# A two-stage graph kernel made one program, with a new block order, new instruction orders and interleaved tails

## The diff under test

- Both stages are one block of instructions for each engine, without a barrier. Tiles of the second stage that are written first lie where nothing of the first is read any more; each engine enters the second stage by semaphores of its own, GpSimd when all table rows are stored.
- First stage: each gather also signals `issued` when GpSimd has issued it, and VectorE waits at each pair of tiles until the gather four tiles past it is issued (`follow`). One-hot tiles are made at the head of each step, and the two message parts of a pair back to back. Results to be stored have two buffers.
- End of the first stage: the tails of the last three blocks are interleaved, with semaphores of their own; ScalarE's weight parts start between the last tail steps.
- Second stage: the last, short block comes first, then 0 to 23. VectorE mixes its 12 weight subtractions with the groups of one-hot tiles. ScalarE's output before the split has a buffer for each layer, and the last sum step, the opening of the accumulators and VectorE's splits take other places in the iteration.

```diff
+AHEAD = 4
+ENDING = 3
...
+    def row_free(self, p, k):
+
+        if p == 0:
+            return 0
+        if k < 2:
+            return SUMS * (p - 1) + 2
+        if PAIRS[k][0] + PAIRS[k][1] <= TILES - self.edge:
+            return 0 if p == 1 and k >= LAST_PAIRS else SUMS * (p - 1) + k + 1
+        return 1 if p == 1 else SUMS * p + 1
...
+def block_at(p):
+
+    return BLOCKS - 1 if isinstance(p, int) and p == 0 else p - 1
...
+            a1 = s2("a1", [128, 2, KH, P], F32R)
+            place(raw_base + 8 * 4 * D)
+            w3_high = s2("w3_high", [128, KH, D], F32R)
+            a2 = s2("a2", [128, 2, KH, P], F32R)
+            aF = [s2(f"aF{n}", [128, KH, P], F32) for n in range(2)]
+            zn = s2("zn", [P, H], F32)
+            hT = s2("hT", [128, 2, KD * P], F32R)
+            bias = s2("bias", [P, 2 * H + D], F32)
+            bng, bnb = s2("bng", [P, D], F32), s2("bnb", [P, D], F32)
+            place(msg_base + 8 * 16 * D)
             w2_high = s2("w2_high", [128, KH, H], F32R)
...
+            def store_table(b, par):
+                wait(sp, table_stored, 16 * b)
+                sp.nop(nofuse=True)
+                wait(sp, x1_stored, 16 * b)
+                sp.nop(nofuse=True)
+                after(sp, dd_of, b, TABLE_MADE)
+                sp.nop(nofuse=True)
+                sp.dma_start(rows(table_dram, b), table[par][:, :, :].rearrange("p a d -> p (a d)").bitcast(F32))\
+                  .then_inc(table_stored, 16)
+                sp.dma_start(rows(x1_dram, b), x1[par][:, :]).then_inc(x1_stored, 16)
+
+            def store_hb(b, par):
+                wait(sp, hb_stored, 16 * b)
+                sp.nop(nofuse=True)
+                after(sp, dd_of, b, HB_MADE)
+                sp.nop(nofuse=True)
+                sp.dma_start(rows(hbase_dram, b), hb[par][:, :]).then_inc(hb_stored, 16)
+
+            def store(b, par):
+                store_table(b, par)
+                store_hb(b, par)
...
+                store_table(BLOCKS - 3, 0)
+                load_xr(BLOCKS - 1)
+                store_hb(BLOCKS - 3, 0)
+                store_table(BLOCKS - 2, 1)
+                store_table(BLOCKS - 1, 0)
+                store_hb(BLOCKS - 2, 1)
+                store_hb(BLOCKS - 1, 0)
+                second_near()
...
+            def near_gathers(q):
+
+                for j in range(LAST_TILES if is_last(q) else TILES):
+                    if j % 2 == 0:
+
+                        pool.wait_ge(message, NP * (q - 1) + j // 2 + 1)
+                        pool.nop(nofuse=True)
+                    pool.indirect_dma_start(
+                        out=raw[:, j, :], out_offset=None, in_=x,
+                        in_offset=bass.IndirectOffsetOnAxis(
+                            ap=src_all[:, q * TILES + j:q * TILES + j + 1], axis=0),
+                        engine_sem=issued,
+                    ).then_inc(gathered[j], 16)
...
+                def row_gather(path, p, b, j):
+
+                    if path.row_free(p, j // 2) > 0:
+                        pool.wait_ge(sum_done, path.row_free(p, j // 2))
+                        pool.nop(nofuse=True)
+                    pool.indirect_dma_start(
+                        out=grow[:, j, :].bitcast(F32), out_offset=None, in_=table_dram,
+                        in_offset=bass.IndirectOffsetOnAxis(
+                            ap=src_all[:, b * TILES + j:b * TILES + j + 1], axis=0),
+                    ).then_inc(got[j], 16)
 
                 def near_program(path):
-                    for q in range(BLOCKS):
-                        near_gathers(path, q)
+                    pool.wait_ge(table_stored, 16 * BLOCKS)
+                    pool.wait_ge(edge_dense, BLOCKS)
+                    last = BLOCKS - 1
+                    for j in range(TILES - path.edge, TILES):
+                        row_gather(path, 0, last - 1, j)
+                    for j in range(LAST_TILES):
+                        row_gather(path, 0, last, j)
+                    for p in range(1, BLOCKS):
+                        for j in range(TILES):
+                            row_gather(path, p, block_at(p), j)
...
+                before, last = BLOCKS - 2, BLOCKS - 1
+                near_block(path, before - 1, 0)
+                near_block(path, before, 1)
+                edge_layer(last, LEAD)
+                near_step(path, last, 0, 0)
+                near_step(path, last, 1, 0)
+                products(before - 1, 2 * KD)
+                products(before - 1, 2 * KD + 1)
+                products(before, 0)
+                products(before, 1)
+                turn(before)
+                products(before, 2)
+                products(before, 3)
+                products(before, 2 * KD)
+                products(before, 2 * KD + 1)
+                near_step(path, last, 2, 0)
+                near_step(path, last, 3, 0)
+                products(last, 0)
+                products(last, 1)
+                turn(last)
+                for part in range(KD, 3 * KD):
+                    products(last, part)
+
...
@@ -1280,11 +1073,13 @@
                     if exists(i):
                         layer1(i, 1)
                     for c in steps:
-                        if c >= SPLIT_SUM and not starts(i):
+                        if SPLIT_SUM <= c < LAST_SUM and not starts(i):
                             near_step(path, i + 1, c)
                     if exists(i):
                         turn_z(path, 0, i, 0)
                         turn_z(path, 0, i, 1)
+                    if LAST_SUM in steps and not starts(i):
+                        near_step(path, i + 1, LAST_SUM)
...
+                before, last = BLOCKS - 2, BLOCKS - 1
+                near_block(path, before - 1, 0)
+                near_block(path, before, 1)
+                norm(before - 1)
+                highs(path, last, last, 2)
+                turned(before)
+                deviation(before - 1)
+                highs(path, last, last, 3)
+                table_high(before - 1, 0)
+                leak(before)
+                norm(before)
                 act.wait_ge(w_in, 16 * (KD + KH + 2))
-                for whole, high_part, _ in pieces:
-                    act.activation(high_part, whole, ACT.Copy).then_inc(w_high, 1)
-                act.wait_ge(bias_in, 48)
-                act.wait_ge(banks_written, 1)
-                act.wait_ge(consts2, 96)
-
-                def open_z(layer, b):
-
-                    for n in range(2):
-                        wait(act, zn_ready[layer][n], b)
-                        at = layer * H + n * 512
-                        act.activation(ps_z[layer][:, n, :], bias[:, at:at + 512], ACT.Copy)\
-                           .then_inc(z_open[layer][n], 1)
+                act.wait_ge(edge_net, NP * last + LAST_PAIRS)
+                turned(last)
...
@@ -1410,21 +1326,26 @@
                     if exists(i - 1):
                         deviation(1, i - 1)
                         normalize(1, i - 1)
+                        if exists(i):
+                            open_z(1, i, 0)
                         relu(1, i - 1, 0)
                         relu(1, i - 1, 1)
-                        if exists(i):
-                            open_z(1, i)
                     if exists(i):
                         deviation(0, i)
                         normalize(0, i)
                         relu(0, i, 0)
                         relu(0, i, 1)
+                        if exists(i - 1):
+                            open_z(1, i, 1)
                         if exists(i + 1):
-                            open_z(0, i + 1)
+                            open_z(0, i + 1, 0)
+                            open_z(0, i + 1, 1)
 
                 def near_program(path):
...
-                TAIL_1 = {(8, 0): 1}
-                TAIL_2 = {(1, 1): 2, (1, 2): 3, (3, 0): 4, (3, 1): 5, (3, 2): 6, (4, 2): 7, (5, 0): 8, (5, 2): 9,
-                          (6, 0): 10, (6, 1): 11, (7, 1): 12}
-
-                OH_THIS = {2: 3, 4: 4, 5: 5}
-                OH_NEXT = {6: 0, 7: 1, 8: 2}
-
-                def near_block(path, b, bank):
-                    def fill(s, place):
-                        if exists(b - 1) and (s, place) in TAIL_1:
-                            tail(b - 1, TAIL_1[s, place])
-                        if exists(b - 2) and (s, place) in TAIL_2:
-                            tail(b - 2, TAIL_2[s, place])
-
-                    for s in range(NP):
-                        if s in OH_THIS:
-                            near_oh(path, b, OH_THIS[s])
-                        q, k = (b, s + LEAD) if s + LEAD < NP else (b + 1, s + LEAD - NP)
-                        j0, m = PAIRS[k]
-                        if has_pair(q, k):
-                            dve.wait_ge(high, NP * q + k + 1)
-                            low_neighbour(q, j0)
-                        fill(s, 0)
-                        if has_pair(q, k) and m == 2:
```

(170 more changed lines are left out.)

1196 lines of the change are left out of this document (649 added, 547 removed).

## The computation

```python
def layer_0(x, src, dst, w, W1, b1, W2, b2):            # _L0_gnn_ref
    n = segment_sum(w[:, None] * x[src], dst)
    out = x @ W1.T + b1 + (n + n * x) @ W2.T + b2
    out = where(out >= 0, out, 0.2 * out)
    return out / maximum(norm(out), 1e-12)

def layer_1(x, src, dst, ea, eps, ...):                 # _L1_gnn_ref
    e = relu(ea @ ee_w1 + ee_b1) @ ee_w2 + ee_b2        # 64 -> 256 -> 256, for each edge
    h = (1 + eps) * x + segment_sum(x[src] + e, dst)
    h = relu(_ln(h @ w1 + b1, g1, be1))                 # 256 -> 1024
    h = relu(_ln(h @ w2 + b2, g2, be2))                 # 1024 -> 1024
    return relu(_ln(x + h @ w3 + b3, bn_g, bn_b))       # 1024 -> 256

x = _layernorm(x + layer_0(x, ...))
return _layernorm(x + layer_1(x, ...))
```

## Baseline

| | |
|---|---|
| median of 3 runs | 1268.8 us (1262.19 to 1270.8) |
| profiled execution: its time, its span | 1271.08 us, 1269.2 us |
| granted TensorE clock, mean | 0.954 |
| PE busy | 1135.6 us (89%) |
| DVE busy | 957.1 us (75%) |
| POOL busy | 848.3 us (67%) |
| ACT busy | 637.8 us (50%) |
| gathers of the first stage, L475 | x399, 407.3 us busy, mean 1021 ns |
| gathers of the second stage, L1145 | x416, 420.3 us busy, mean 1010 ns |

### Profiler output for the unedited kernel

The page is one execution under the profiler, slowest core; times in us unless marked ns, Lnnn a source line. Parts: engine busy times, 40 slices in busy tenths (PEclk is TensorE's granted clock), DMA queues, the critical chain, the costliest instruction groups (busy, mean ns, idle before and its releaser), DMA issues.

```text
span 1269.2 us, 24042 instructions
## 1 busy us (share of the span) xinstructions
PE 1135.6 (89%) x5685; PEld 940.4 (74%) x5685; DVE 957.1 (75%) x2804; ACT 637.8 (50%) x1525; POOL 848.3 (67%) x842
## 2 busy tenths in 40 slices
PE   6988999899989989982589999999999999999885
PEld 4766877677777767762378888888888888888774
DVE  6988989798888989877237777777777777777653
ACT  4665666565666666655025345435434534543541
POOL 7777777777777777744777667766766766776200
PEclk9998999998989999996589999999999999999987
DMA  6556766666655555543677666666766766776300
GB/s 175 146 157 173 205 186 183 182 181 193 186 170 169 164 170 164 173 129 115 200 216 210 199 195 201 204 200 194 205 198 194 208 190 201 201 203 198 89 9 12
DMA packets 100566, 220.42 MB, mean 174 GB/s; under 512 B 19303, under 2 KB 51041, under 8 KB 100513
## 3 DMA queue, kind: packets, MB, share of 16 engines
q0 software_dynamic: 53248, 163.63, 45.9%
q1 hardware_dynamic: 47264, 56.23, 14.0%
HBM read 203.48 MB, written 16.31 MB: 173 GB/s over the span
## 4 chain that ended last, share of the span: by engine, by line
PE 33%; ACT 9%; DVE 4%; issue 4%; POOL 3%; DMA 0%; DVEq 0%; ACTq 0%; POOLq 0%
PE ps_z L1210 23%; ACT aF L1393 5%; PE ps_y L1210 5%; POOL grow L1145 3%; PE ps_tr L1257 3%; ACT zn L1379 2%; ACT ps_z L1355 2%; PE ps_s L1182 1%; PE ps_s L1184 1%; ACT mv L1369 1%; DVE bs L1494 0%; DVE mv L1505 0%; DVE a L1530 0%; DVE oh L116 0%; PE ps_tr L1204 0%
## 5 line engine op out<-in xcount | busy, mean ns | idle before, releaser
L1145 POOL DMA_INDIRECT grow<-table_dram,src_all x416 | 420.3, 1010 | 207.6 <-issue 132.0
L475 POOL DMA_INDIRECT raw<-in_x,src_all x399 | 407.3, 1021 | 121.6 <-issue 108.2
L660 ACT ACTIVATE msg<-raw,w_sb 128x256 fp32r<-128x256 f32 x416 | 202.8, 504 | 171.2 <-DMA raw<-in_x,src_all 147.6
L1210 PE MATMUL ps_z<-w_high,a 128*128 128x512 f32 x800 | 264.4, 402 | 0.2
L816 DVE SCALAR_TENSOR_TENSOR msg<-raw,w_sb,msg 128x256 fp32r<-128x256 f32 x416 | 188.2, 477 | 78.2 <-ACT msg L663 77.9
L523 PE MATMUL ps_sum<-msg,oh 128*128 128x512 f32 x464 | 231.4, 499 | 8.8 <-DVE msg L822 7.8
L518 PE MATMUL ps_e<-we,attr 65*128 65x256 f32 x832 | 230.1, 399 | 6.1 <-DVE msg L822 4.7
L116 DVE TENSOR_SCALAR oh<-lane,rel 128x128 fp32r<-128x128 f32 x928 | 202.3, 303 | 1.5
L518 PEld LDWEIGHTS ps_e<-we,attr 65*128 65x128 f32 x832 | 160.1, 198 | 40.6 <-issue 8.5
L525 PE MATMUL ps_sum<-msg,oh 128*128 128x512 f32 x464 | 186.6, 402 | 0.0
L1210 PEld LDWEIGHTS ps_z<-w_high,a 128*128 128x128 f32 x800 | 151.0, 189 | 37.6 <-issue 0.3
(11 more groups left out here) (110 smaller groups left out, 1595.9 us busy)
## 6 DMA issues: line engine op xcount, KB each, us to landing
attr<-in_attrT SPq DMA_DIRECT2D x50, 192.0 KB
grow<-table_dram,src_all POOLq DMA_INDIRECT x416, 3.7
table_dram<-table SPq DMA_DIRECT2D x25, 256.0 KB
raw<-in_x,src_all POOLq DMA_INDIRECT x399, 5.7
w_raw<-in_m_w SPq DMA_DIRECT2D x12, 512.0 KB, 6.6
attr<-in_attrT SPq DMA_DIRECT2D x25, 160.0 KB
xs<-in_x SPq DMA_DIRECT2D x25, 128.0 KB
xTb<-in_xT SPq DMA_DIRECT2D x25, 128.0 KB
```

The costliest lines, as they stand in the source:

```text
L475: pool.indirect_dma_start(out=raw[:, j, :], out_offset=None, in_=x, in_offset=bass.IndirectOffsetOnAxis(ap=src_all[:, q * TILES + j:q * TI ...
L660: act.activation(msg[:, j, 0, 0:D], raw[:, j, :], ACT.Copy, scale=w_sb[:, tile_cols(n, j)])
L1145: pool.indirect_dma_start(out=grow[:, j, :].bitcast(F32), out_offset=None, in_=table_dram, in_offset=bass.IndirectOffsetOnAxis(ap=src_all[ ...
L1210: mm = pe.matmul(acc, left[a], right[b], start=False, stop=stop and a == 1, skip_group_check=True)
```

## Timing with the edit

Change in run time: -3.8%.

The changed kernel takes 1219.9 us (median of 4 runs, 1217.9 to 1224.4) against 1269.8 us for the kernel before (median of 4, 1262.2 to 1274.2; its first three runs had a median of 1268.8): a ratio of 0.9618, 95% interval 0.9564 to 0.9672. The profiled execution took 1219.81 us, its mean granted TensorE clock is 0.969, against 0.954 before.

What follows compares the result with a forecast made beforehand. GpSimd's gathers were taken to pace the first stage, TensorE to nearly saturate the second. From 1268.8 us, 10 (first stage), 19 (turn) and 2 (second stage) came off: 1237.8, predicted as 1238 us, range 1218 to 1258.

Steps and rivals of the forecast that it cites:

- 2 us given back: Second stage: one long-block sum moves into the saturated part, 9 tiles x 0.24 us, costing 2 us.
- Second stage, forecast 2 us: TensorE is busy 196.45 of 200 us, so new orders give at most 9 us over 500; 2 us counted.
- First stage, forecast 10 us: Gathers lose some 32 us while VectorE works; tying VectorE to them gives back a third, 10 us.
- strongest way to a slower kernel: First stage: signal or held VectorE lengthens each gather's period 0.1 us, 40 us in all, 1288 us; chance of slower 0.06.
- Turn of the stages, forecast 21 us less 2 us given back later: Between the stages: 5 + 2 + 4 + 10 - 2 = 19 us gained, all of it counted.
- a chain of 10 us: End of first stage: the last block's tail, about 10 us, waits behind the tail of the block before.
- interleaving: End of first stage: running the last blocks' tails interleaved gives about 5 us.
- Gathers start 2.6 us sooner behind the table, forecast 2: Stage turn: no barrier and ScalarE splitting weights during the tail start gathers some 2 us sooner after the last table.
- the short block (forecast 10): Second stage start: 9 gathers for 18 before first h, 27 for 35 before second; 8 x 1.25 = 10 us.
- weight subtractions that end sooner against the gathers (forecast 4: Stage turn: VectorE's twelve weight subtractions still hold up GpSimd's gather, but start 4 us sooner.

## Looking back

### Why the prediction held its range, and where it was wrong

The forecast was 1238 us, 1218 to 1258; 1219.9 us was measured. The direction held. The range held by 2 us, and by luck: behind the second block's input to the dense layers 26 us more were gained than the forecast's sum gave (2 us won there and 2 us given back), in the turn of the stages 3 us more, and in the first stage 8 us less. Without the loss that the new wait brings to the first stage the kernel takes 1210.1 us, outside the range.

**The main cause.** The largest single part of the gain is VectorE's new order in the second stage: it makes both statistics of the next z before it splits the last layer's output. With that order alone put back the kernel took 1237.9 us, 18.0 us more; with all new orders of the second stage put back, 1241.2 us, 21.3 us more. The other large parts are the short block first (10.1 us more with the old block order, 1230.0 us) and the interleaved tails: last sum to last table half 18.1 us before and 9.3 us after, read from the two traces and not tried alone. In the first stage a gain of some 10 us from the new places of the one-hot tiles and a loss of as much from the new wait nearly cancel.

**Second stage, forecast 2 us, measured 25.7 us.** This is the step that failed. The forecast took the idle time of TensorE, 3.55 of 200 us, for all that an order could give, 9 us at most. The profile of the kernel before shows what that reading leaves out (timeline, all engines; h is a block's input to the dense layers, z the output of a layer before its normalization, zn the normalized z, aF the output before its split in two parts, ps_s the sum of gathered rows):

```profile
809.21 0.40 PE L1210 MATMUL ps_z<-w_high,hT 128*128 128x512 f32 x1
...
809.73 1.07 PE L1257 MATMUL ps_tr<-ident,zn 128*128 128x128 f32 x8
...
812.00 0.43 DVE L1528 CAST a<-aF 128x512 fp32r<-128x512 f32 x1 [1.66 <-ACT aF L1393]
...
812.47 0.69 DVE L1530 TENSOR_TENSOR a<-aF,a 128x512 fp32r<-128x512 f32 x1
...
813.08 0.69 DVE L1494 BATCH_NORM_STATS2 bs<-ps_z 128x6 f32<-128x512 f32 x1
...
814.94 0.78 ACT L1379 ACTIVATE zn<-ps_z,mv 128x512 f32<-128x512 f32 x1 [0.42 <-DVE mv L1507]
...
815.27 0.28 PE L1184 MATMUL ps_s<-grow,oh 128*128 128x256 f32 x1
...
815.86 1.07 PE L1257 MATMUL ps_tr<-ident,zn 128*128 128x128 f32 x8 [0.32 <-ACT zn L1379]
```

VectorE makes the split of the last layer's output (812.00 and 812.47) between the two statistics of the next z; the second statistics start at 813.08 though the last matmul of that half of z started at 811.81 us. So z is normalized late (814.94) and the transposes on TensorE come 0.59 us behind the last sum matmul, where such matmuls follow each other in 0.12 us. Of these 0.47 us lost the profile shows 0.32 us as idle. At 809.73 the transposes start 0.52 us behind a matmul with the regular spacing of 0.23 us, and no idle time is shown. The busy time of such a matmul is 0.40 us, longer than its spacing, so a gap of up to 0.17 us is hidden behind each.

Start to start over sixteen iterations, the steps into the three groups of transposes add up to 1.37 us an iteration before and 0.86 us after; those between matmuls of z to 13.35 and 12.96 us; all others to 9.62 and 9.65 us. That is the 0.87 us by which the step from h to h fell (24.35 to 23.48 us in these sixteen). The 0.4 us at z are for the most part a closer regular spacing, 0.234 us in the middle before and 0.227 us after. No run shows why it became closer, and by itself it was worth nothing: with all orders of the second stage put back it was 0.227 us too, but the steps into the transposes took 1.58 us and the iteration 24.32 us. With VectorE's order alone put back, the step from the last sum matmul to the transposes took 1.22 us, against 0.59 us before and 0.38 us after. It is this wait for z that sets the step. Of the 0.87 us the shown idle time, 0.46 us an iteration before and 0.10 us after, holds less than half.

The Trainium skill, Perfetto Trace Analysis, "Summary: the profiler window per engine type", says that the end of a TensorE instruction is an estimate and not its measured end. This trace agrees: the matmuls that start 0.23 us apart are counted 0.40 us each, so each counted end lies behind the start of the next.

The same place after the change:

```profile
803.70 0.70 DVE L1701 BATCH_NORM_STATS2 bs<-ps_z 128x6 f32<-128x512 f32 x1 [1.55 <-PE ps_z L1003]
...
805.46 0.78 ACT L1298 ACTIVATE zn<-ps_z,mv 128x512 f32<-128x512 f32 x1 [0.43 <-DVE mv L1714]
...
806.01 0.28 PE L974 MATMUL ps_s<-grow,oh 128*128 128x256 f32 x1
806.07 0.42 DVE L1735 CAST a<-aF 128x512 fp32r<-128x512 f32 x1
...
806.38 1.06 PE L1050 MATMUL ps_tr<-ident,zn 128*128 128x128 f32 x8
```

The second statistics start at 803.70, ahead of the splits (806.07), z is normalized at 805.46, and the transposes come 0.37 us behind the last sum matmul (806.01), a loss of 0.25 us. The wait is smaller and not gone. Of the 25.7 us the orders give 20, by the run with all of them put back; 1.9 us behind the last h belong to the short block's new place, and the rest is not assigned.

**First stage, forecast 10 us, measured 1.6 us.** The forecast said that tying VectorE to the gathers would give back a third of the 32 us that gathers lose while VectorE works. Two parts of the change were taken as one. The new places of the one-hot tiles do give it: without the wait the last sum came at 553.2 us against 563.1 us before, and with the one-hot tiles in their old groups it went back to 563.3 us and the kernel from 1210.1 us to 1223.0 us (9.9 us more than a kernel timed beside it whose waits were long satisfied, 1213.1 us). The wait on the gathers takes it away: without it the changed kernel took 1210.1 us, 9.8 us less, at the same mean gather (989 ns against 993 ns between 120 and 520 us). The forecast named VectorE held back as the strongest way to a slower kernel, at 0.1 us a gather or 40 us; the way was real, and about 10 us deep. In the changed kernel VectorE's messages trail their gathers by 7.5 us at block 3 and by 19.5 us at block 14, against 5 to 9 us without the wait, and again 5 to 9 us where the same waits are long satisfied. VectorE's waits of the changed kernel, 120 to 520 us:

```profile
DVE msg L1469 <- issue: 12.3, 5, 3.6
DVE oh L133 <- PE ps_sum L825: 8.5, 4, 2.5
DVE oh L133 <- DMA raw<-in_x,src_all: 6.9, 5, 1.6
```

12.3 us of its idle time, five stretches, have no event as their end, and in or just ahead of each an instruction fetch begins. With the same instructions in the loop, but waiting for gathers long issued, so that none of these waits holds VectorE up, the kernel took 1213.1 us: most of the loss comes where the waits hold VectorE up, and not from the added instructions. Why there are 43 instruction fetches between 150 and 480 us in the one case and 6 in the other, and what share of the loss is theirs, is not settled. The Trainium skill, Runtime: NRT & Kernel Launch, "Instruction fetch mechanics", says that a taken branch to code outside the two blocks an engine holds forces a fetch before it goes on. By that rule alone two loops of the same instructions would fetch alike; these traces differ, 43 fetches and 6.

**Turn of the stages, forecast 21 us less 2 us given back later, measured 24.1 us.** The mechanisms held. The tail of the last block, behind the last sum, was forecast as a chain of 10 us and takes 9.3 us, down from 18.1 us; interleaving was put at 5 us and measured 8.9 us, so that term was mis-sized. Gathers start 2.6 us sooner behind the table, forecast 2. From the first gather to the second h 12.6 us were gained, forecast 14: the run with the old block order puts 9.1 us of it on the short block (forecast 10), which leaves 3.5 us for the weight subtractions that end sooner against the gathers (forecast 4; not tried alone). The granted clock rose here too, from 0.80 to 0.91 between 600 and 700 us; what part it has in these 3.5 us no run separates. The subtractions still hold gathers up: 9.56 us under a run of eight subtractions, while two gathers of 0.96 and 0.95 us passed at 573.57 and 574.84 us, the first of them although two subtractions ran from 572.50 to 574.85 us. The Trainium skill, SBUF — State Buffer, "Who interferes with whom", says that a VectorE instruction with two inputs in SBUF contends with a GpSimd instruction that reads SBUF. The trace agrees for the held gathers, though not for the one at 573.57 us: the subtraction has two such inputs, the gather reads its indices, and a gather that takes 0.95 us otherwise took 13.71 us under 13.70 us of subtractions before the change.

### What to carry to other kernels

A TensorE that is shown 98% busy can still have 3.5% to give: here the counted ends of its matmuls, 0.40 us at a spacing of 0.23 us, cover short gaps, and less than half of the 0.87 us won in each 24.35 us had been shown as idle. Count the spacing of starts, and see which instruction of another engine stands in front of what TensorE waits for next. When a new order and a new wait come in one change, time them apart: here the new places of the one-hot tiles gained about 10 us and the wait on the gathers that came with them lost about as much. Where a pipeline starts on a gather, begin with the block that needs the fewest gathers: it was worth 10 us of 1230.

### What the runs showed of the hardware that was not expected

The same loop of VectorE, with waits that hold in one kernel and are long satisfied in the other, came with 43 and with 6 instruction fetches of the core between 150 and 480 us. A gather that met a run of eight two-input subtractions of 128 x 1024 elements (9.15 us together) took 9.56 us, against 0.95 us undisturbed; another, that started within a run of two (572.50 to 574.85 us), took 0.96 us. The three gathers that were held, 13.71, 9.56 and 2.68 us long, each ended 0.82 to 0.83 us behind the last subtraction of their run: nearly the 0.95 us of an undisturbed gather, as if each had got little done before the run was over. The middle spacing of TensorE's 128x512 matmuls in the second stage was 0.234 us in the kernel before and 0.227 us in the changed one, at a granted clock of 1.00 in both; why is open.
